# Seventeen-row matmul tails made 80 rows tall, an earlier buffer fill and a new order of steps in a four-layer conditioned network

**Profiler page.** The page is one execution under the profiler, slowest core; times in us unless marked ns, Lnnn a source line. Parts: engine busy times, 40 slices in busy tenths (PEclk is TensorE's granted clock), DMA queues, the critical chain, the costliest instruction groups (busy, mean ns, idle before and its releaser), DMA issues. The chain is left out here.

```text
span 332.8 us, 8771 instructions; the slowest of 8 cores (323.9 to 332.8 us)
## 1 busy us (share of the span) xinstructions
PE 311.8 (94%) x3537; PEld 262.0 (79%) x3537; DVE 204.4 (61%) x761; ACT 159.8 (48%) x362; POOL 78.2 (24%) x104
## 2 busy tenths in 40 slices
PE   6899999999999899999999989999988988999994
PEld 6365984989877677798869878887887776999994
DVE  3657847546897898586947784553665486333611
ACT  1413473514345446515143764565484636934831
POOL 3231439206217521332004000203203020020000
PEclk9997897755999999999999999997999999999999
DMA  6855433202000000000179100000000000000000
GB/s 117 194 183 129 119 105 84 81 0 60 8 2 3 3 2 1 3 2 2 45 193 286 42 2 2 2 0 2 4 0 2 2 2 2 0 3 2 18 3 18
DMA packets 9993, 14.37 MB, mean 43 GB/s; under 512 B 2418, under 2 KB 6349, under 8 KB 9824
## 3 DMA queue, kind: packets, MB, share of 16 engines
q1 hardware_dynamic: 9136, 13.49, 14.7%
q10 hardware_dynamic: 816, 0.32, 0.6%
HBM read 13.49 MB, written 0.31 MB: 41 GB/s over the span
## 5 line engine op out<-in xcount | busy, mean ns | idle before, releaser
L1829 PE MATMUL p_S<-s_warm 128*128 128x128 bf16 x1028 | 80.9, 237 | 2.0 <-POOL s_warm L981 1.0
L1829 PEld LDWEIGHTS p_S<-s_warm 128*128 128x128 bf16 x1028 | 69.9, 107 | 11.1 <-issue 5.2
L1501 DVE TENSOR_REDUCE s_MX<-p_S 128x4 f32<-128x512 f32 x48 | 30.4, 683 | 6.4 <-PE p_S L1883 6.0
L1965 PE MATMUL p_B<-s_pC,s_H 128*128 128x144 f32 (+1 forms) x240 | 31.7, 288 | 0.1
L1829 PE MATMUL p_B<-s_warm 128*128 128x128 bf16 x320 | 25.9, 233 | 6.2 <-DVE s_SC L1793 1.8
L1229 ACT ACTIVATE s_H<-p_B,s_pC 128x256 f32<-128x256 f32 (+1 forms) x49 | 22.7, 474 | 17.3 <-PE p_B L1814 16.9
L1965 PEld LDWEIGHTS p_B<-s_pC,s_H 128*128 128x128 f32 (+1 forms) x240 | 30.1, 190 | 0.5 <-ACT s_H L1229 0.3
L1179 ACT ACTIVATE s_Pm<-p_S 128x1024 f32<-128x1024 f32 x24 | 23.8, 1023 | 7.9 <-PE p_S L1911 7.8
L1829 PEld LDWEIGHTS p_B<-s_warm 128*128 128x128 bf16 x320 | 20.3, 104 | 9.2 <-DVE s_SC L1793 2.1
L1054 POOL TENSOR_TENSOR s_IS<-s_RC,s_halfp 64x6 f32<-64x6 f32 (+1 forms) x16 | 16.6, 1036 | 40.9 <-DVE s_RC L1708 40.7
L1019 POOL TENSOR_TENSOR s_s<-s_s,s_half 128x32 f32<-128x32 f32 x4 | 21.7, 5434 | 7.7 <-DVE s_s L1469 7.7
(11 more groups left out here) (293 smaller groups left out, 656.5 us busy)
## 6 DMA issues: line engine op xcount, KB each, us to landing
s_pC<-in_rotw SPq DMA_DIRECT2D x8, 256.0 KB, 3.5
s_SG<-in_main SPq DMA_DIRECT2D x6, 288.5 KB, 4.4
s_GATE<-gates SPq DMA_DIRECT2D x3, 576.0 KB, 4.8
s_pC<-in_pack SPq DMA_DIRECT2D x1, 1450.0 KB, 8.0
s_SGS<-in_mains SPq DMA_DIRECT2D x6, 180.3 KB, 5.5
s_pC<-in_mod SPq DMA_DIRECT2D x2, 432.0 KB
s_pC<-in_pack SPq DMA_DIRECT2D x2, 362.5 KB, 7.5
s_pC<-in_rott SPq DMA_DIRECT2D x8, 64.0 KB, 3.9
```

What stands on the lines that cost most here:

```text
L1501: e.tensor_reduce(MX[n % 2][:, 4 * q:4 * q + 4], bank["s1", (n, q // 2)][:, 512 * (q % 2):512 * (q % 2) + 512].rearrange("p (h k) -> p h k ...
L1829: e.matmul(bk[:, 0:128], warm[:, :], warm[:, :], start=True, stop=True)
L1965: ins = e.matmul(bk[:, 256 * i2:256 * i2 + C], hb[0:n, c, 128 * t:128 * t + 128], w2[l][0:n, 5 * x + c, :], start=(c == 0), stop=(c == 4))
```

**Timings so far.**

| what | value |
|---|---|
| median of 3 runs | 334.29 us (333.47 to 335.39) |
| profiled execution | 334.58 us |
| its span, the slowest core (core 4) | 332.8 us, mean granted clock 0.944 |
| its quickest core (core 6) | 323.9 us, mean granted clock 0.968 |
| TensorE busy (core 4) | 311.8 us (94%) |
| of it `warm` products (line 1829) | 80.9 + 25.9 us |
| VectorE, ScalarE, GpSimd busy | 204.4, 159.8, 78.2 us |

**Reference program.**

```python
def block(x, c):                                  # layers 0, 2, 3
    mod = silu(c) @ w_mod + b_mod                 # 144 -> 6 * 144
    sh1, sc1, g1, sh2, sc2, g2 = split(mod, 6)
    q, k, v = heads((ln(x) * (1 + sc1) + sh1) @ w_qkv + b_qkv)   # layer 0: q, k = ln(q), ln(k)
    x = x + g1 * (softmax(q @ k.T * 9 ** -0.5) @ v @ w_proj + b_proj)
    h = ln(x) * (1 + sc2) + sh2
    return x + g2 * mlp(h)                        # gelu, 576 wide; layer 3: the best 2 of 4 experts
def rotate(x, cond):                              # layer 1, between 0 and 2
    U, _ = qr(P)                                  # 144 x 64
    R = expm(skew(silu(cond) @ W.T + b))          # 64 x 64 for each sequence
    z = x @ U
    return x + (z @ R - z) @ U.T
```

**Modification.** The tiles that hold 16 or 17 rows (the second part of the modulation and projection weights, of the condition and of U) become 80 rows tall. The rows beyond are zeros: GpSimd clears the weight tiles, and the DMA of the 17 rows waits for that. The matmuls read 80 rows. ScalarE's fill of the three `QK` buffers takes its operand from a constant and stands ahead of the wait for `cond`. The constants of `order` and `plan` change, so all lists of instructions and the number of `hum` steps are new; the replay now counts 64-row tilings as half busy.

```diff
-RESERVED = {"dve": 300}
-WINDOW, SLOW_BELOW, FAST_ABOVE, SHARE = 3413.33, 0.335, 0.773, 0.0
-FLOOR, MOST = 0.583, 8
-HUM = 55, -131
+RESERVED = {"dve": 267}
+WINDOW, SLOW_BELOW, FAST_ABOVE, SHARE = 3413.33, 0.255, 0.867, 0.0
+FLOOR, MOST = 0.581, 7
+HUM = 55, -101
 AWAKE = 1000
-HUMP = -7
+HUMP = -58
...
-            busy = p.ns * (SHARE if tiling[0] == 32 else 1)
+            busy = p.ns * {32: SHARE, 64: 0.5}.get(tiling[0], 1)
...
-FIRST = -50.0
-FSTEP = 4.42
-ROT = -0.85
-E1 = -11.97
+FIRST = -47.51
+FSTEP = 3.14
+ROT = -0.23
+E1 = -39.42
 W2 = 20.0
-W3 = 96.84
-SQ = -31.92
-LATE = 110.0
-AGE = 600
-BASE3 = 143.33
+W3 = 94.57
+SQ = -22.86
+LATE = 69.22
+AGE = 723
+BASE3 = 134.55
 PAIR = 2
-MLP2 = 2
-MLP3 = 6
-MOE = 6
+MLP2 = 3
+MLP3 = 7
+MOE = 4
 TWIN = 1
-START = {"switch": 0.477, "lend": -0.24}
+START = {"switch": -0.418, "lend": 0.159}
...
-        sT1, sT2 = sb("sT1", [128, B]), sb("sT2", [17, B])
+        sT1, sT2 = sb("sT1", [128, B]), sb("sT2", [80, B])
...
+        tails = [WM[0][1][:, 0:864], WM[1][1], packP[0][1][:, :], packP[2][1][:, :], packP[3][1][:, :], U2[:, :]]
+        CLEAR = {"mod0": 1, "mod2": 2, "mod3": 2, "proj0": 3, "proj2": 4, "proj3": 5, "u2": 6}
...
-                        e.dma_start(packP[l][1][:], a[f"proj{l}"][128:145]).then_inc(SEM[f"d_pp{l}"], 16)
+                        w.wait_ge("z_tail", CLEAR[f"proj{l}"])
+                        e.dma_start(packP[l][1][0:17, :], a[f"proj{l}"][128:145]).then_inc(SEM[f"d_pp{l}"], 16)
...
+            for t in tails[0:3]:
+                e.memset(t, 0.0).then_inc(SEM["z_tail"], 1)
             for k in range(NVA):
...
             e.memset(XHM[:], 0.0).then_inc(SEM["z_pool"], 1)
+            for t in tails[3:6]:
+                e.memset(t, 0.0).then_inc(SEM["z_tail"], 1)
...
+            w.wait_ge("z_pool", 2)
+            for k in range(NQK):
+                e.mul(QK[k][:].bitcast(F32), halfp[:, 0:1].to_broadcast([128, 2 * KAT + 18]), 0.0).then_inc(SEM["z_misc"], 1)
             w.wait_ge("d_first", 48)
             e.activation(ex1[:], condT1[:], ACT.Exp, scale=-1.0).then_inc(SEM["sil_a"], 1)
             e.activation(ex2[:], condT2[:, 0:B], ACT.Exp, scale=-1.0).then_inc(SEM["sil_a"], 1)
-            for k in range(NQK):
-                e.mul(QK[k][:].bitcast(F32), eye[:, 0:1].to_broadcast([128, 2 * KAT + 18]), 0.0).then_inc(SEM["z_misc"], 1)
...
-                    e.matmul(bk[0:B, 0:432], sT2[:, :], wm[1][:, c], start=False, stop=True).then_inc(SEM["mod_mm"], 1)
+                    e.matmul(bk[0:B, 0:432], sT2[:, :], wm[1][0:80, c], start=False, stop=True).then_inc(SEM["mod_mm"], 1)
...
-                    e.matmul(bk[:, 0:C], OCT[n % 2][0:17, 128:256], wp[l][1], start=False, stop=True).then_inc(SEM["pj"], 1)
+                    e.matmul(bk[:, 0:C], OCT[n % 2][0:80, 128:256], wp[l][1], start=False, stop=True).then_inc(SEM["pj"], 1)
...
-                    e.matmul(bk[:, 0:128 * G], U2[0:16, :], RX[r][1][:, :], start=False, stop=True).then_inc(SEM["ru"], 1)
+                    e.matmul(bk[:, 0:128 * G], U2[:, :], RX[r][1][:, :], start=False, stop=True).then_inc(SEM["ru"], 1)
```

More of the change, by code:

```diff
@@ L177, in memset @@
     def memset(self, o, v):
-        return self.lane(cols(o))
+        return self.part(80 + 0.9 * cols(o)) if self.name == "pool" else self.lane(cols(o))
     def tensor_copy(self, o, x):
@@ L715, in program @@
                 packC[l] = sb(f"pC{l}", [128, 725])
-            packP[l] = (sb(f"pP1{l}", [128, C]), sb(f"pP2{l}", [17, C]))
+            packP[l] = (sb(f"pP1{l}", [128, C]), sb(f"pP2{l}", [80, C]))
             wp[l] = packP[l][0][:, :], packP[l][1][:, :]
@@ L731, in program @@
         ex1, ex2, SR, BD = sb("ex1", [128, B]), sb("ex2", [128, B]), sb("SR", [128, B]), sb("BD", [128, 4, B])
-        sT1, sT2 = sb("sT1", [128, B]), sb("sT2", [17, B])
+        sT1, sT2 = sb("sT1", [128, B]), sb("sT2", [80, B])
         eye2, gqk = sb("eye2", [128, 64]), sb("gqk", [128, 32, HD])
-        U1, U2, UT = sb("U1", [128, 128]), sb("U2", [16, 128]), sb("UT", [128, C])
+        U1, U2, UT = sb("U1", [128, 128]), sb("U2", [80, 128]), sb("UT", [128, C])
         JW = sb("JW", [128, 16])
@@ L747, in program @@
         QOT, PW, SN, I3 = sb("QOT", [64, C]), sb("PW", [64, 2, D]), sb("SN", [64, D]), sb("I3", [64, D])
-        WE = packC[3][:, 2048:2912], sb("WM2", [17, 864])
+        WE = packC[3][:, 2048:2912], sb("WM2", [80, 864])[:, :]
         ZT, WZ = (sb(f"ZW{i}", [128, 128 * G])[:, :] for i in range(2))
@@ L783, in program @@
         FM = (sb("FM1", [128, 128 * G]), sb("FM2", [80, 128 * G]))
-        RX = [(RW1[r][:, 0:128 * G], RW1[r][0:16, 128 * G:256 * G]) for r in range(NG)]
+        RX = [(RW1[r][:, 0:128 * G], RW1[r][0:80, 128 * G:256 * G]) for r in range(NG)]
         XHA, XHM = sb("XHA", [128, 2, 208]), sb("XHM", [128, G, 208])
@@ L793, in program @@
         rt3 = sb("rt3", [128, 2, 16 * G])
-        WM = [(Pm[0][:, 0:1024], Pm[0][0:17, 1024:2048]), (WE[0][:, :], WE[1][:, :])]
+        WM = [(Pm[0][:, 0:1024], Pm[0][0:80, 1024:2048]), (WE[0][:, :], WE[1][:, :])]
         MR = [Pm[1][0:B, 1024 * i:1024 * i + 864] for i in range(2)]
@@ L806, in program @@
                      "fx fz fzc ft ftc fu fe fi fq fn fnc pq pqw pqt pu pua e1 e1c d_rw0 d_rw1 e3 e3v e4v e5 e5a e6t e6 e6v e7 "
-                     "e7v sq sqc sqo sqb ef out d_gs0 d_gs2 d_gs3 d_gt0 d_gt2 d_gt3 xhp mxhp z_h z_warm d_first d_small d_late z_pool "
+                     "e7v sq sqc sqo sqb ef out d_gs0 d_gs2 d_gs3 d_gt0 d_gt2 d_gt3 xhp mxhp z_h z_tail d_first d_small d_late z_pool "
                      "qea qev bi fv").split():
@@ L917, in sync_program @@
                 e.dma_start(MODS[l][0][0][:, 0:864], a[f"mod{l}"][0:128]).then_inc(SEM[f"d_mod{l}"], 16)
-                e.dma_start(MODS[l][0][1][:, 0:864], a[f"mod{l}"][128:145]).then_inc(SEM[f"d_mod{l}"], 16)
+                w.wait_ge("z_tail", CLEAR[f"mod{l}"])
+                e.dma_start(MODS[l][0][1][0:17, 0:864], a[f"mod{l}"][128:145]).then_inc(SEM[f"d_mod{l}"], 16)
             e.dma_start(half[:], a["half"]).then_inc(SEM["d_small"], 16)
@@ L926, in sync_program @@
                     e.dma_start(WM[1][0][:, 0:864], a[f"mod{l}"][0:128]).then_inc(SEM[f"d_mod{l}"], 16)
-                    e.dma_start(WM[1][1][:, 0:864], a[f"mod{l}"][128:145]).then_inc(SEM[f"d_mod{l}"], 16)
+                    w.wait_ge("z_tail", CLEAR[f"mod{l}"])
+                    e.dma_start(WM[1][1][0:17, 0:864], a[f"mod{l}"][128:145]).then_inc(SEM[f"d_mod{l}"], 16)
                 elif stage == "mg":
@@ L980, in gpsimd_program @@
             w = Waits(e)
-            e.memset(warm[:], 0.5).then_inc(SEM["z_warm"], 1)
+            e.memset(warm[:], 0.5).then_inc(SEM["z_pool"], 1)
             e.memset(halfp[:], 0.5).then_inc(SEM["z_pool"], 1)
+            for t in tails[0:3]:
+                e.memset(t, 0.0).then_inc(SEM["z_tail"], 1)
             for k in range(NVA):
@@ L1004, in gpsimd_program @@
                     w.wait_ge(*at("ln_p", u))
-                    w.wait_ge("z_pool", 3)
+                    w.wait_ge("z_pool", 4)
                     if u:
@@ L1051, in gpsimd_program @@
                     n = 2 if late else 6
-                    w.wait_ge("z_pool", 1)
+                    w.wait_ge("z_pool", 2)
                     w.wait_ge(*at("fr", t, 7 if late else 5))
@@ L1289, in scalar_program @@
                     e.copy(U1[:, :], bank["pu", i][:, C:C + 128]).then_inc(SEM["pua"], 1)
+                    w.wait_ge("z_tail", CLEAR["u2"])
                     e.copy(U2[0:16, :], bank["pu", i][0:16, C + 128:C + 256]).then_inc(SEM["pua"], 1)
@@ L1826, in tensor_program @@
                 if stage == "hum":
-                    w.wait_ge("z_warm", 1)
+                    w.wait_ge("z_pool", 1)
                     bk = take(stage, i)
```

**Forecast.** TensorE was taken to set the pace almost everywhere, with cost in the early clock, chain waits and back-to-back matmuls. The sum 334.3 - 1.2 - 1.0 - 4.5 = 327.6 us gave a forecast of 327.5 us, range 319 to 336 us.

**Outcome.** The kernel now needs 4.9% less time.

The kernel with the change took 321.05 us (median of 4 runs, 317.44 to 324.94) against 334.84 us for the kernel before, a ratio of 0.9511 with a 95% interval of 0.9404 to 0.9619. A second measurement beside the kernel before gave 319.15 us, ratio 0.9493 (0.9408 to 0.9579). The ratios are taken over the quicker executions of each kernel alone, which leaves out 322.23 and 324.94 us of the kernel after; the medians are over all of them and differ by 13.8 us.

The account below looks back on a forecast made before the run.

Parts of the forecast that it names:

- Tails of the projections: Twelve projections: if the 17-row tile is the cause, each gains about 0.3 us; some four on the final chain, 1.2 us.
- Tails of the modulation: Modulation products with tall tails: claimed to gain tenths of a us more, with no separate term in the sum.
- Early fill: Opening: 3.15 us off ScalarE after cond lets VectorE start the QR chain earlier; less added GpSimd memsets, 1 us.
- Clock and order: First 80 us: denser work and new order regain half of the up to 9 us lost by clock phase, 4.5 us.
- The way to the other side: New order meets another low-clock stretch or fills less of a wait: about 341 us; chance 0.16 for slower by over 0.5%.

**Why the prediction was right in its direction and too small.**

**The cause of the gain.** The main cause is the taller tails. With the order of instructions as before and the tails of 16 and 17 rows made 80 tall, the kernel took 327.39 us, 0.9736 of the kernel before, which is 8.8 us of 334.84 us. In the new order, putting the short tails back cost 331.41 against 321.05 us, which is 10.4 us. The new order and the early fill with short tails are at 0.9895 of the kernel before, which is 3.5 us. Two things come with the tall tails. TensorE no longer pauses for about 0.1 us at each change between tile heights, which is shown at a full clock. And the cores stood at the low clock for less time, in the old order between 40 and 60 us (mean clock 0.85 before, 0.93 with tall tails) and in the new one (0.92 with short tails, 1.00 with tall ones). Why is not shown: with 20 small products of 80 rows added, which change no height, four of eight cores fell all the same. The new order has an effect of its own: between 60 and 80 us the eight cores had a mean of 0.69 with the old order and tall tails, while seven of them had 1.00 with the new order and short ones. On a typical core that is worth more than the time says. The median of all core spans was about 330.7 us before, 322.3 us with the new order and short tails, and 315.4 us after; but the slowest core counts, and 11 of 40 still ended over 324 us with short tails, none of 64 after.

**The step that failed.** The prediction gave the tall tails 1.2 us, tenths more for the modulation and an unstated share of the 4.5 us for clock and order, 327.5 us in all. The direction was right; the sum was half of what was measured, 6.8 of 13.8 us. What was too small was the price of the short tails: 8.8 to 10.4 us, of which the modulation alone made 5.3 us and only 1.2 us of that were pauses. The new order with the early fill gave 3.5 us by itself, against 5.5 us for clock, order and fill in the sum; that the two are near is luck, as half of a difference between two cores of the kernel before is no measure of a new order.

**Tails of the projections, 1.2 us.** The prediction took 0.3 us for each of twelve projections and counted four, those on the final chain. The size was right: a projection took 0.88 us from start to start with 17 rows, 0.60 us with 80. The count was right for the old order and too small for the new one. Between the end of the rotation (layer 1) and the last down projection (the end of layer 3), where eight projections lie, cores without a fall of the clock took 150.92 us with short and 149.84 us with tall projections in the old order, 1.1 us; in the new order they took 148.15 and 146.12 us, 2.0 us. Not every one gained: where products of 27 rows follow, the 17-row tail ran beside them, and a projection with eight of them took 1.04 us, against 1.28 us with 80 rows. On the slowest core projections and x U were worth more: with the modulation alone made tall the kernel took 331.57 us, with all tails 327.39 us, about 3.5 us by their ratios, though the intervals allow 1 to 6 us.

**Tails of the modulation, "tenths more".** This term missed most. With the six pairs of modulation products alone made tall the kernel took 331.57 us, 0.9842 of the kernel before, which is 5.3 us. The pause for a change of height is 0.1 us (starts 0.82 against 0.72 us apart at the full clock), twelve times 0.1 us or 1.2 us in all. The rest, some 4 us, is put down to the clock and was not measured alone: before, six of eight cores fell near the modulation of layer 3 and stayed at 0.50 for 7 to 10 us; with all tails tall four fell, for about 3 us. Three of the six fell ahead of the first of these products, so that their short tails pull the clock down is not shown. The Trainium skill, in the page "TensorEngine Tiling (Array Packing)", section "Key Properties", says that changing the tiling mode drains TensorE; the trace agrees, with a pause of 0.1 us, and products of 64 rows paid it as those of 17 did (0.82 us).

**Early fill, 1.0 us.** Alone it gave 334.52 us, ratio 0.9969 with an interval up to 1.0008: the size fits, and no effect isn't excluded. VectorE's first copy of the QR chain moved from 11.73 to 9.15 us in the whole change, and to 10.78 us with the fill alone; so the chain gained about 1 us at its start, not the 3.15 us that ScalarE was spared.

**Clock and order, 4.5 us.** The prediction took the quickest core of before (323.9 us) as the best that the change could reach, and half of the way to it. But that core had low stretches too (0.74 from 20 to 40 us, 0.83 from 60 to 80 us), and after the change even the slowest core of the traced execution (318.1 us) is 5.8 us ahead of it: all eight have 1.00 from 40 to 80 us. Nor does the clock alone order the cores: after the change the one with the highest mean clock (0.989) ended second to last, at 317.8 us. The term also looked at the first 80 us only, but 6.40 of the 14.7 us between the slowest cores lie between the end of the rotation and the last down projection (152.52 to 146.12 us). Of these, 1.6 us is a fall of the clock that no longer comes (150.92 us on cores without it), 2.8 us the new order (148.15 us) and 2.0 us the tall tails.

**The way to the other side, about 341 us.** The fear was one more low stretch in the new order. It came in part: between 132 and 144 us seven of eight cores stood at 0.50 for about 7 us in both traced executions, where core 4 had 1.00 before. The one core without it was the quickest each time, by 1.8 and 2.5 us; what the others lost to it was not measured alone. The order also has a stretch with little margin between 40 and 60 us: with 20 small products added four of eight cores fell there, to 0.66 to 0.83 for that stretch, and the kernel took 329.87 us. As it stands, the kernel did not fall there in either traced execution.

**What to carry to other kernels.**

Where a contraction leaves a tail of 17 rows between 128-row tiles, it can pay to pad it with zeros past 64 rows: 80 rows took no longer than 17 (0.89 us for a pair of 432 columns), and two changes of height, about 0.1 us each, went away; 64 rows gained nothing. Look at the next product first: in front of products of 27 rows the short tail was the quicker one (1.04 against 1.28 us). With eight cores and the slowest counting, look at the granted clock of all cores in each stretch, not at the profiled one: the best core is no ceiling (323.9 us before, 318.1 us on the slowest core after), and a rare fall on one core costs the whole kernel. An experiment that adds a little work to a finely placed order needs a control that adds the same work without the effect.

**What the runs showed of the hardware that was not expected.**

A tail of 64 rows was no better than one of 17 (330.0 and 331.41 us), and one of 80 gave 321.05 us. With small products added to the new order, TensorE's clock stood at 0.66 on one core, a mix of its two levels of 2.4 and 1.2 GHz, over 20 us in which the engine was busy for 20.00 us in the profile; before it fell the engine ran products of 4 columns. Another core ran the same instructions, kept 1.00 and ended 14.3 us earlier. The Trainium skill, in the page "TensorE: Matmul & The Clock Gate", section "What's actually happening", says that the gate goes by how busy the engine has recently been and runs freely against the kernel's start, so that the moment of a change differs from run to run; the difference between the cores agrees, but a busy share of 20.00 in 20 us in the profile did not keep the full clock.
